# Turning later layers' weights, context and mask as items of a score ring, in steps 1 to 3

### Which function is being tuned?

```python
x = _layernorm(x + _L0_attn_ref(x, ...))                      # attention 0, causal
x = _layernorm(x + _L0_xattn_ref(x, ctx_1024, masks, ...))    # attentions 1 (given mask), 2 (context), then feed-forward
x = _layernorm(x + _L0_ffn_ref(x, ...))                       # mixture of 32 experts
x = _layernorm(x + _L1_attn_ref(x, w_in, b_in, w_out, b_out)) # attention 3: qkv = x @ w_in.T, window mask
x = _layernorm(x + _L1_xattn_ref(x, ctx_1024, ctx_1024, mask, Wq, ...))  # attention 4: query @ Wq.T, given mask
x = _layernorm(x + _L1_ffn_ref(x, ...))                       # mixture of 8 experts
```

### Which lines change?

The transposes become entries of the score ring: the mask at the end of step 1, the weights as two entries at the end of step 2, the context as two at the end of step 3. VectorE copies them in place of ScalarE. The loads of the rows move from step -2 to step 1, those of attention 1's weights and biases from step -1 to the end of step 0, and those of attention 2's weights from step 1 to step 2.

```diff
+        GIVEN_ITEM, WEIGHT_ITEMS, CONTEXT_ITEMS = 0, (1, 2), (3, 4)
+        ITEMS_IN_STEP = {1: (GIVEN_ITEM,), 2: WEIGHT_ITEMS, 3: CONTEXT_ITEMS}
...
+                for k in ITEMS_IN_STEP.get(i, ()):
+                    yield ("t", k)
...
-                    if i == -2:
-                        load_rows()
-                    if i == -1:
-                        load_matrices(1)
-                        load_biases(1)
                     if lo <= i + 1 < hi:
                         send_max(i + 1, 0)
...
+                    if i == 0:
+                        load_matrices(1)
+                        load_biases(1)
                     if i == 1:
+                        load_rows()
+                    if i == 2:
                         load_matrices(2)
-                    if i == 2:
                         load_biases(2)
...
-            def turn_inputs():
...
+            def turn_item(k):
+
+                at = m_at["t", k]
+                pe.wait_ge(m_used, at - 2)
+                if k == GIVEN_ITEM:
+                    pe.wait_ge(given_made, 1)
+                    for kb in range(QB):
+                        for qb in range(QB):
+                            mm = pe.transpose(psM[:, at % 3, 0:S].bitcast(BF16)[:, kb * S + qb * P:kb * S + (qb + 1) * P],
+                                              given[:, qb, kb * P:(kb + 1) * P], ident_b[:, :])
+                else:
+                    pe.wait_ge(rows_loaded, 16 * 7)
+                    for c in range(4):
+                        rows = w_rows[:, 4 * WEIGHT_ITEMS.index(k) + c, :] if k in WEIGHT_ITEMS \
+                            else ctx_rows[:, 4 * CONTEXT_ITEMS.index(k) + c, :]
+                        mm = pe.transpose(psM[:, at % 3, c * P:(c + 1) * P], rows, ident[:, :])
+                mm.then_inc(m_full, 1)
...
-                    if i == -1:
-                        turn_inputs()
+                    for k in ITEMS_IN_STEP.get(i, ()):
+                        turn_item(k)
...
-            def copy_inputs():
...
-                    if i == -1:
-                        copy_inputs()
...
+            def copy_item(k):
+
+                at = m_at["t", k]
+                dve.wait_ge(m_full, at + 1)
+                src = psM[:, at % 3, :]
+                if k == GIVEN_ITEM:
+                    mm = dve.tensor_copy(givenT[:, :, :].rearrange("p a q -> p (a q)"), src[:, 0:S].bitcast(BF16))
+                elif k in WEIGHT_ITEMS:
+                    for c, w in enumerate((Wq, Wk, Wv, Wo)):
+                        mm = dve.tensor_copy(w[:, 3 + WEIGHT_ITEMS.index(k), :], src[:, c * P:(c + 1) * P])
+                else:
+                    b = 2 * CONTEXT_ITEMS.index(k)
+                    mm = dve.tensor_copy(ctxT[:, b:b + 2, :].rearrange("p b q -> p (b q)"), src)
+                mm.then_inc(m_used, 1)
...
+                    for k in ITEMS_IN_STEP.get(i, ()):
+                        copy_item(k)
```

More of the change, by code:

```diff
@@ L891, in second_mixture @@
                 pe.transpose(psX[:, 0, 0:E1 * NF], b1_rows[:, :], ident[0:E1 * NF, 0:E1 * NF]).then_inc(setup_pe, 1)
-                pe.wait_ge(setup_act, 14)
+                pe.wait_ge(setup_act, 1)
                 score_tokens(lambda b: (x_ready, NSTEP - B + b + 1), B, router[:, :],
@@ L1177, in second_mixture @@
             def second_mixture():
-                act.wait_ge(setup_pe, 14)
+                act.wait_ge(setup_pe, 1)
                 act.activation(b1_cols[:, :], psX[:, 0, 0:E1 * NF], ACT.Copy).then_inc(setup_act, 1)
```

### Where does the old version spend its time?

The page is one execution under the profiler, slowest core; times in us unless marked ns, Lnnn a source line. Parts: engine busy times, 40 slices in busy tenths (PEclk is TensorE's granted clock), DMA queues, the critical chain, the costliest instruction groups (busy, mean ns, idle before and its releaser), DMA issues.

```text
span 783.1 us, 16424 instructions
## 1 busy us (share of the span) xinstructions
PE 608.6 (78%) x6032; PEld 457.6 (58%) x6032; DVE 524.8 (67%) x1767; ACT 333.1 (43%) x712; POOL 208.2 (27%) x250
## 2 busy tenths in 40 slices
PE   4799989999989684648998225879999996257992
PEld 2566766666555373538998214657766664136992
DVE  3656899998987247887761056567899953675534
ACT  2155666666777331202344111446666663003330
POOL 5111111112221214065661474311111001025411
PEclk9999999999999885858999657789999997556997
DMA  5724454433330300014877134323333220001310
GB/s 121 180 65 111 101 125 97 102 84 89 92 83 28 98 1 27 1 31 87 239 218 206 44 92 117 82 48 83 85 86 81 73 84 27 1 8 50 100 35 27
DMA packets 66609, 64.76 MB, mean 83 GB/s; under 512 B 7977, under 2 KB 60898, under 8 KB 63650
## 3 DMA queue, kind: packets, MB, share of 16 engines
q1 hardware_dynamic: 63602, 57.68, 28.3%
q0 software_dynamic: 2928, 6.04, 3.8%
HBM read 51.14 MB, written 12.06 MB: 81 GB/s over the span
## 4 chain that ended last, share of the span: by engine, by line
PE 42%; DVE 25%; issue 11%; DMA 9%; POOL 6%; ACT 3%; SPq 2%; POOLq 0%; DVEq 0%; ACTq 0%
PE ps L671 5%; PE ps L692 4%; PE ps L649 4%; DVE ps L1308 4%; DVE arena L1540 3%; DMA stackK<-k_parts_dram 3%; PE ps L863 3%; PE ps L977 2%; PE ps L674 2%; PE ps L877 2%; DMA stackQ<-mT 2%; PE ps L951 2%; POOL arena L1913 2%; DVE mx L1312 2%; PE ps L704 2%
## 5 line engine op out<-in xcount | busy, mean ns | idle before, releaser
L1094 ACT ACTIVATE arena<-ps 128x512 f32<-128x512 f32 (+1 forms) x320 | 172.7, 553 | 80.3 <-PE ps L674 31.6
L671 PE MATMUL ps<-stackQ,stackK 76*128 76x256 bf16 (+1 forms) x640 | 142.4, 268 | 13.9 <-DMA stackQ<-mT 13.1
L1312 DVE TENSOR_REDUCE mx<-ps 128x2 f32<-128x256 f32 (+1 forms) x192 | 110.4, 597 | 44.8 <-PE ps L653 28.4
L649 PE MATMUL ps<-stackK,stackQ 73*128 73x256 bf16 (+1 forms) x640 | 128.2, 273 | 14.0 <-DMA stackK<-k_parts_dram 14.0
L1308 DVE CUSTOM_DVE_ANT_0 ps<-ps,given 128x256 f32<-128x256 f32 x256 | 101.1, 454 | 3.9 <-PE ps L649 3.8
L671 PEld LDWEIGHTS ps<-stackQ,stackK 76*128 76x128 bf16 x640 | 59.9, 98 | 66.8 <-issue 25.4
L692 PE MATMUL ps<-arena,v_aug 128*32 128x256 f32 (+1 forms) x1280 | 95.2, 372 | 1.9 <-ACT arena L1094 1.0
L1884 POOL TENSOR_TENSOR rstd<-var_eps,neg_half 128x2 f32<-128x2 f32 x36 | 25.5, 709 | 220.1 <-DVE var_eps L1401 165.8
L649 PEld LDWEIGHTS ps<-stackK,stackQ 73*128 73x128 bf16 x640 | 64.2, 102 | 21.9 <-DMA stackK<-k_parts_dram 14.8
L674 PE MATMUL ps<-givenT,ident_b 128*128 128x256 bf16 x256 | 63.3, 273 | 0.0
L1898 POOL DMA_INDIRECT slot_rows<-x_dram,tok x40 | 49.2, 1230 | 52.8 <-DVE tok L1552 42.2
(11 more groups left out here) (287 smaller groups left out, 1193.9 us busy)
## 6 DMA issues: line engine op xcount, KB each, us to landing
stackQ<-q_parts_dram SPq DMA_DIRECT2D x60, 192.0 KB
stackK<-k_parts_dram SPq DMA_DIRECT2D x20, 576.0 KB
wg_b<-in_L_ffn_wg SPq DMA_DIRECT2D x16, 256.0 KB, 4.3
wu_b<-in_L_ffn_wu SPq DMA_DIRECT2D x16, 256.0 KB, 4.5
wd_b<-in_L_ffn_wd SPq DMA_DIRECT2D x16, 256.0 KB, 5.5
q_parts_dram<-q_parts SPq DMA_DIRECT2D x60, 64.0 KB
k_parts_dram<-k_parts SPq DMA_DIRECT2D x20, 192.0 KB
slot_y_dram<-y_rows SPq DMA_DIRECT2D x32, 80.0 KB
```

Of the source, the lines that this page charges most:

```text
L649: mm = pe.matmul(dst, stackQ[0:KEY_ROWS, buf, h, qb * P:(qb + 1) * P], stackK[0:KEY_ROWS, buf, h, 0:kw], start=True, stop=kind in (KEYS, G ...
L671: mm = pe.matmul(dst, stackK[:, buf, h, kb * P:(kb + 1) * P], stackQ[:, buf, h, q0:S], start=True, stop=kind == KEYS)
L1094: act.activation(probsT[:, unit % 3, i:i + 2, q0:S], psE[:, at % 3, :].rearrange("p (h q) -> p h q", h=2)[:, :, q0:S], ACT.Exp, scale=SCAL ...
L1312: mm = dve.tensor_reduce(mx[:, qb, h:h + 2], psM[:, at % 3, :].rearrange("p (h k) -> p h k", h=2)[:, :, 0:kw], AX, ALU.max, negate=True)
```

### How long did it take before?

| | us |
|---|---|
| median of 3 runs | 795.01 |
| lowest and highest | 788.41, 796.94 |
| the profiled execution's time | 784.87 |
| its span | 783.1 |
| TensorE busy | 608.6 (78%) |
| VectorE busy | 524.8 (67%) |
| ScalarE busy | 333.1 (43%) |
| GpSimd busy | 208.2 (27%) |

### What did the forecast say?

The prediction took the serial transposes and ScalarE copies to bound the first ramp. From 795.0 us it took 7.5 and added 1.0, 2.3 and 0.5, giving 791.3, and leaned to 790 us, range 781 to 798.

### Did it help?

Change in run time: -0.72%.

The changed kernel took 785.81 us (median of 20 runs, 781.14 to 790.88) beside 795.27 us for the kernel before (20 runs, 786.47 to 801.06). The ratio of the two is 0.9928, with a 95% interval of 0.9904 to 0.9953, that is 3.8 to 7.6 us less.

What follows compares the result with a forecast made beforehand.

Steps and rivals of the forecast that it cites:

- The transposes are the ramp's last wait, 7.5 us: First ramp, TensorE: the serial transposes and ScalarE copies, 33.69 to 41.20 us, delay the first exponential matmul; removing them saves 7.5 us.
- the send of the first maxima is the next one, 34.00 us: SyncE's queue: item 0's max transfer waits behind ten loads until 34.00 us; with them moved, exponentials start about 33.7 us.
- VectorE's set-up work takes back 1 us: First ramp: VectorE's set-up after the row maxima, hidden behind the transposes before, may take back about 1 us.
- The turned pieces at the ends of steps 1 to 3 cost 2.3 us: Ends of steps 1 to 3: five added ring items cost TensorE 2.3 us, part perhaps hidden in waits for maxima.
- The moved loads of attention 1 add 0.5 us: Layer 1's weight and bias loads, moved behind the max transfer of item 0, may add about 0.5 us.
- The sum, 791.3 us: Whole kernel: 795.0 - 7.5 + 1.0 + 2.3 + 0.5 = 791.3 us.
- the lean to 790 us: Whole kernel: forecast set slightly below the sum, at 790 us, for what hides.
- the likeliest case: Whole kernel: time within 1% of before, chance 0.70, against 0.25 for faster and 0.05 for slower by over 1%.
- The strongest way to the other side, 804 us: Layer 1's loads collide with step 1's stack loads and items stall the score ring at step ends: 804 us.

### Why was the prediction right?

The main cause of the measured gain is the hole in TensorE's ramp. Before, TensorE finished the row-max scores of item 0, then turned weights, context and mask pair by pair with a ScalarE copy between, and began the exponentials of step 0 at 41.20 us; after, it begins them at 32.86 us, directly behind the scores, 8.3 us sooner. Cut behind the first segment, the two kernels took 282.08 and 277.78 us, and 279.68 against 274.05 us at the same granted clock. The whole kernel went from 795.27 to 785.81 us, with a ratio of 0.9904 to 0.9953.

Point by point:

- *The transposes are the ramp's last wait, 7.5 us, and the send of the first maxima is the next one, 34.00 us.* Right, and the runs show both. With the transposes moved and the loads left, the first exponential waited for that send until 38.50 us and the kernel took 788.29 us, ratio 0.9941 to 1.0018; with the loads moved and the transposes left it started at 42.48 us and the kernel took 793.83 us, no gain. Only together do they give the 8.3 us (the prediction had 7.5 us, without the 0.9 us wait before the first transpose). One part came out otherwise: the prediction let the transfer of the maxima hold the start until 33.7 us, but, sent at 30.19 us, it had landed by 32.86 us and held nothing.
- *VectorE's set-up work takes back 1 us.* It showed as one wait of 0.60 us.
- *The turned pieces at the ends of steps 1 to 3 cost 2.3 us.* 1.7 us in one pair of traces: the trace of the changed kernel with nothing turned was ahead by 3.2 us before the first of them and by 4.9 us behind the last; its timed runs, brought to the same clock, point to 2 to 3 us. The weights hid in a wait for transfers, as the prediction allowed; 1.3 us went around the context, where TensorE waited for VectorE's maxima and copies.
- *The moved loads of attention 1 add 0.5 us.* From the issue of the store of item 2's keys to the first score that needs them it took 12.0 us against 11.2 us before. With the loads moved away from there the kernel took 786.48 us, ratio 0.9931 against 0.9928: not measurable.
- *The sum, 791.3 us, and the lean to 790 us.* The median came out lower, at 785.81 us, inside the range, and the ratio's interval means 3.8 to 7.6 us, where the terms of the sum left 3.7 us and the forecast 5 us. The direction, the range and the likeliest case, a change within 1%, held. The absolute time says less than the ratio: the sum started from 795.0 us, the median of three runs, and the unchanged kernel had medians of 795.27, 792.88 and 788.71 us in three sets of runs (20, 29 and 11). With the sizes as measured the sum is 8.3 - 0.6 - 1.7 - 0.7 = 5.3 us, or 4.3 us with the slower rate in step 0 that the next point tells of; the cut kernels gave 4.3 us by the medians and 5.6 us at the same clock.
- *What the prediction left out: TensorE's clock.* In the profiled execution of the change the clock was at half behind the wait before step 1 and step 0 ran longer at the slower rate. Together this gave back some 3.8 us there (estimates: 1 us in step 0, 2.8 us in step 1), so that the trace's lead was only 1.1 us at the maxima of item 5. That the forecast held all the same is in part luck, since it had no term for this. But the kernel before loses time to the clock as well: 29 runs of it had a mean granted clock of 0.8726 and a mean time of 792.6 us, 20 runs of the change 0.8733 and 786.0 us. At about 9 us for 0.01 the clock accounts for 0.6 of these 6.6 us, so the gain is not a gain of the clock that the profile shows. (That clock reads 1.00 in the ramp, so the slower rate in step 0 is not in it and stays in the times compared.)
- *The strongest way to the other side, 804 us by stalls of the score ring and collisions,* did not come: the stalls were 0.60 and 0.70 us on TensorE, and the collision 0.7 us.

What stays open is why the profiled execution of before (784.87 us at 0.879) was quicker than its usual run; there is only this one trace of the whole kernel before, so where its usual run loses time was not seen. The move of attention 2's weights from step 1 to step 2 was not tested by itself either.

### What carries over to other kernels?

When one stretch holds two waits side by side, here a chain of transposes until 41.20 us and a transfer queued behind ten loads that would end at 38.50 us, each fix alone gives little and only both give the whole; look for the second wait before pricing the first. Work that is needed much later is cheap at the end of a step that waits for a transfer anyway (the weights cost nothing there) and costs about its length where the copying engine has no slack (the context's two copies took 1.28 us, and about 1.3 us went around them). And where executions of one kernel differ by 2%, do not subtract two profiles' spans: compare times at the same granted clock, or cut both kernels behind the stretch in question.

### What did the runs show of the hardware?

The time of one kernel follows the mean granted clock of the execution: before ran from 785.34 us at 0.882 to 801.39 us at 0.865, about 9 us for 0.01. The Trainium skill, "TensorE: Matmul & The Clock Gate", in its Part 1 on the clock gate, says that the number of slow matmuls before the clock rises varies from run to run of one kernel. The traces agree: the same matmul of step 0, of 256 columns, took 0.30 us at 42.24 us in the trace of the changed kernel and 0.42 us at 42.53 us in that of the changed kernel cut behind its first segment, which is the same program up to there.

The length of a wait alone did not tell whether the clock fell behind it. Before step 1 TensorE waited 1.91 + 0.48 us with the change, and the granted clock was 0.50 behind it; without the items it waited 1.17 + 1.23 us, as long in all, and the clock stayed at 1.00. With attention 1's loads ahead of step 0 it waited less, 1.08 + 0.92 us, and the clock still fell, to 0.60 from 55 to 60 us. The rows without the items:

```profile
54.73 0.28 PE L671 MATMUL ps<-stackQ,stackK 76*128 76x256 bf16 x1 [1.17 <-DMA stackQ<-mT]
56.47 0.23 PE L649 MATMUL ps<-stackK,stackQ 73*128 73x128 bf16 x1 [1.23 <-DMA stackK<-k_parts_dram]
```
```profile
56.40:62.00 5.60, 5.53 (x60) 4.33 (x61) 3.71 (x11) 3.33 (x8) 0.67 (x1) 1.00 0.23 59
```

And the granted clock of the ramp is not to be trusted in these traces: after the change it read 1.00 from 23 to 42 us, while matmuls of 256 columns took 0.42 us there and 0.27 us later.
